# Perceiver layer on one core: the opening of cross attention moved into the last group of self attention

### What is the reference?

```python
x1 = ln(ln(x))
x2 = x1 + mha(x1, x1, causal=True)       # 16 heads, then an MLP with gelu
x3 = ln(x2)
x4 = x + x3 + mha(x3, ctx, causal=False) # the softmax runs over 1601 context rows
x5 = x4 + linear_attention(ln(x4))
out = x5 + shared_ffn(ln(x5)) + gated_expert_ffn(ln(x5))  # ternary weights, 8 experts

def mha(x, y, ...):
    xn, yn = ln(x, lnx), ln(y, lny)
    a = softmax(einsum(q(xn), k(yn)) * D ** -0.5)
    x_out = x + merge(a @ v(yn)) @ li1 + b
    return x_out + gelu(ln(x_out, ln3) @ li2 + b2) @ li3 + b3
```

### What was edited?

The opening's tiles and semaphores go into a class `Ahead`, which lives through self attention. The last group of self attention and its end have order lists of their own on each engine, in which the items of the opening stand between the stages: `query` and `turned` (batch 0's context) in the last group; `long`, `short`, `rest`, `rows` (the maximum pass) and `next` (batch 1's context) in the end. The opening uses 4 banks in place of a ring of 3. The turned contexts are copied by ScalarE, before by VectorE. The loads of the feed-forward weights stand behind the load of context 2, and their comparisons and ternaries stand one batch later. In the last stage six tiles and `act1` use the room of `ctx_T` and `q`.

```diff
...
-        def passes(engine, order, walk, between=lambda x: None):
+        LAST_ON_PE = """turn3 scores0 scores1 hid0 hid1 scores2 hid2 hid3 scores3 mlp turn_probs0 sums0 turn_probs1 sums1
+                        query0 query1 query2 query3 out0 turn_probs2 sums2 out1 turn_probs3 sums3 out2 out3 turned0 turned1 turnq"""
+        LAST_ON_ACT = """turn3 exp0 exp1 hid0 hid1 hid2 hid3 exp2 probs0 exp3 att0 probs1 att1 query0 query1 query2 query3
+                         probs2 att2 probs3 att3 turned0 turned1 turnq"""
+        LAST_ON_DVE = """shift0 shift1 normalise0 shift2 normalise1 shift3 moments4 normalise2 normalise3 means0 apply4 moments5
+                         variances0 apply5 start means1 query0 query1 query2 query3 moments3 turned0 turned1 variances1 long0 apply3"""
+        LAST_ON_POOL = "mask0 mask1 clear power4 mask2 mask3 centre0 power5 scale0 split0 centre1 power3"
+        END_ON_PE = """long0 long1 long2 turn3 long3 hid0 hid1 long4 hid2 long5 hid3 long6 long7 mlp next0 next1
+                       short0 short2 short4 short6 rest0 rest1 rows turnq"""
+        END_ON_ACT = "turn3 hid0 hid1 hid2 hid3 long0 long1 long2 long3 long4 long5 long6 long7 next0 next1 turnq"
+        END_ON_DVE = """long1 long2 long3 long4 long5 long6 long7 moments4 next0 next1 short0 short2 apply4 short4 moments5
+                        short6 rest0 rest1 rows apply5"""
+        END_ON_POOL = "scale1 split1 power4 power5"
+        AHEAD = ("query", "turned", "long", "next", "short", "rest", "rows")
+        ahead = w["ahead"]
+
...
+        def passes(engine, order, walk, last, end):
 
             walk(stages(" ".join(w for w in order.split() if w.startswith("item")), ("next",)), -1)
             walk(stages(order, ("this", "next")), 0)
             with engine.Fori(0, GROUPS - 2) as g:
                 walk(stages(order, ("before", "this", "next")), g + 1)
-            walk(stages(order, ("before", "this")), GROUPS - 1)
-            between(GROUPS)
-            walk(stages(order, ("before",)), GROUPS)
+            walk(named(last), GROUPS - 1)
+            walk(named(end), GROUPS)
 
...
+                ahead.place_max(sp, 0, 0)
...
+                        elif stage == "clear":
+                            pool.wait_ge(scored, GROUPS * pairs)
+                            pool.wait_ge(masked, x * pairs + 2)
+                            context.clear(pool)
+                        elif stage == "centre":
+                            context.centre(pool, p, p)
+                        elif stage == "scale":
+                            context.scale(pool, p, p)
+                        elif stage == "split":
+                            context.split(pool, p, p)
...
-                def context_of_0(x):
-
-                    pool.wait_ge(scored, GROUPS * pairs)
-                    pool.wait_ge(rstd_ready, GROUPS * NORMS - 2)
-                    context.clear(pool)
-                    context.normalise(pool, 0, 0)
-                    context.split(pool, 0, 0)
-
-                passes(pool, ON_POOL, walk, context_of_0)
-                context.normalise(pool, 1, 1)
+                passes(pool, ON_POOL, walk, LAST_ON_POOL, END_ON_POOL)
...
-                def context_of_both(x):
-                    context.means(dve, 0, 0)
-                    context.variances(dve, 0)
-                    context.means(dve, 1, 1)
-
-                passes(dve, ON_DVE, walk, context_of_both)
-                context.variances(dve, 1)
+                passes(dve, ON_DVE, walk, LAST_ON_DVE, END_ON_DVE)
...
@@ -724,9 +752,11 @@
                             act.wait_ge(q_turned, x)
                             act.activation(w["xqT"][:, bass.ds((x - 1) * GN, GN)], ps[:, TURN, :], ACT.Identity, scale=vec("a2_lnx_g"),
                                            bias=vec("a2_lnx_b")).then_inc(q_taken, 1)
+                        elif stage in AHEAD:
+                            ahead.raise_to_act(act, *item_of(stage, p))
...
+                        elif stage in AHEAD:
+                            if (stage, p) == ("query", 0):
+                                pe.wait_ge(shifted, GROUPS * pairs)
+                            ahead.put(pe, *item_of(stage, p))
...
+class Ahead:
+
+
+    BANKS = 4
...
+    def take(self, engine, item):
+
+        n = self.taken.get(engine, 0)
+        self.taken[engine] = n + slots(item)
+        return n, self.ps[:, n % self.BANKS, :], self.ps[:, (n + 1) % self.BANKS, :]
...
+    def put_scores(self, item, bank, beside, slot):
+
+        nc, kind, k = self.nc, item[0], item[1]
+        if kind == "rest":
+            for m in range(4):
+                last = nc.tensor.matmul(bank[:, TLAST * m:TLAST * m + TLAST], self.q_hi[0:CY, slot, P * (4 * k + m):P * (4 * k + m) + P],
+                                        self.ctx_T[0:CY, slot, LAST:LAST + TLAST], start=True, stop=True)
+            return last
+        t0, t1 = (0, 4) if kind == "long" else (4, PAIRS)
+        width = P * (t1 - t0)
+        for m in range(1 if kind == "long" else 2):
+            for r, b in enumerate((bank, beside)):
+                rows = slice(CY * r, CY * r + CY)
+                last = nc.tensor.matmul(b[:, width * m:width * m + width], self.q_hi[rows, slot, P * (k + m):P * (k + m) + P],
+                                        self.ctx_T[rows, slot, P * t0:P * t1], start=True, stop=True)
+        return last
...
+    def put(self, pe, kind, k):
+
+        n, bank, beside = self.take("pe", (kind, k))
+        free = n + slots((kind, k)) - self.BANKS
+        if free > 0:
+            pe.wait_ge(self.done, free)
+        if kind == "query":
+            for h in range(4):
+                last = self.nc.tensor.matmul(bank[:, P * h:P * h + P], self.w["query_fold"][:, 4 * k + h, :, :].rearrange("p u c -> p (u c)"),
+                                             self.w["xqT"][:, 0:2 * S], start=True, stop=True)
+        elif kind in ("turn", "next"):
+            x = 0 if kind == "turn" else 1
+            if k == 0:
+                pe.wait_ge(self.context.parts_ready, x * 2 + 2)
+            last = self.put_turn(k, bank)
+        elif kind == "rows":
+            pe.wait_ge(self.max_ready, 1)
+            last = self.nc.tensor.transpose(bank[0:H // 2, 0:P], self.neg_max[:, :], self.w["ident"][:, :])
+        else:
+            if (kind, k) == ("long", 0):
+                pe.wait_ge(self.done, n)
+            last = self.put_scores((kind, k), bank, beside, 0)
+        last.then_inc(self.filled, slots((kind, k)))
+        if kind in ("turn", "next") and k == 1:
+            pe.wait_ge(self.filled, n + 1)
+            pe.sem_inc(self.context.parts_turned, 1)
+
+    def raise_to_act(self, act, kind, k):
+
+        n, bank, beside = self.take("act", (kind, k))
+        if kind == "query":
+            act.wait_ge(self.filled, n + 1)
+            act.copy(self.new_queries(self.q_hi, k), bank.rearrange("p (h b s) -> p h b s", h=4, b=2)).then_inc(self.high_done, 1)
+        elif kind in ("turn", "next"):
+            act.wait_ge(self.filled, n + 1)
+            m, slot = (P * 8, P * (TJ - 8))[k], 0 if kind == "turn" else 1
+            act.copy(self.ctx_T[:, slot, P * 8 * k:P * 8 * k + m], bank.bitcast(F16)[:, 0:m]).then_inc(self.copied, 1)
+
+    def take_max(self, item, bank, beside, done):
+
+        reduce, part_max, k = self.nc.vector.tensor_reduce, self.part_max, item[1]
+        if item[0] == "long":
+            reduce(part_max[:, k, 0:1], bank, AX.X, ALU.max).then_inc(done, 1)
+            return reduce(part_max[:, k, 1:2], beside, AX.X, ALU.max)
+        if item[0] == "short":
+            two = lambda b: b.rearrange("p (k t) -> p k t", k=2)
+            reduce(part_max[:, k:k + 2, 2], two(bank), AX.X, ALU.max).then_inc(done, 1)
+            return reduce(part_max[:, k:k + 2, 3], two(beside), AX.X, ALU.max)
+        return reduce(part_max[:, 4 * k:4 * k + 4, 4], bank[:, 0:4 * TLAST].rearrange("p (k t) -> p k t", k=4), AX.X, ALU.max)
+
+    def maxima(self, dve, done, n):
+
+        dve.wait_ge(done, n)
+        self.nc.vector.tensor_reduce(self.neg_max[:, :], self.part_max[:, :, :], AX.X, ALU.max, negate=True).then_inc(self.max_ready, 1)
+
+    def take_on_vector(self, dve, kind, k):
+
+        n, bank, beside = self.take("dve", (kind, k))
+        if kind == "rows":
+            self.maxima(dve, self.done, n)
+        dve.wait_ge(self.filled, n + slots((kind, k)))
+        if kind in ("turn", "next"):
+            dve.wait_ge(self.copied, (0 if kind == "turn" else 2) + k + 1)
+            dve.sem_inc(self.done, 1)
+            return
+        if kind == "query":
+            dve.wait_ge(self.high_done, k + 1)
+            last = self.nc.vector.tensor_tensor(self.new_queries(self.q_lo, k), bank.rearrange("p (h b s) -> p h b s", h=4, b=2),
+                                                self.new_queries(self.q_hi, k), ALU.subtract)
+        elif kind == "rows":
```

(107 more changed lines are left out.)

79 lines of the change are left out of this document (44 added, 35 removed).

### What does the profiler show before the change?

The page is one execution under the profiler, slowest core; times in us unless marked ns, Lnnn a source line. Parts: engine busy times, 40 slices in busy tenths (PEclk is TensorE's granted clock), DMA queues, the critical chain, the costliest instruction groups (busy, mean ns, idle before and its releaser), DMA issues. The chain is left out here.

```text
span 1665.8 us, 26056 instructions
## 1 busy us (share of the span) xinstructions
PE 1464.1 (88%) x10425; PEld 708.0 (42%) x10425; DVE 1084.5 (65%) x2100; ACT 723.9 (43%) x868; POOL 522.6 (31%) x419
## 2 busy tenths in 40 slices
PE   4678786379899999999999999999999877889788
PEld 3345454223333333333333333333433434464647
DVE  8767875676865766656666575666654365767574
ACT  1445442125455455555555555545555211232334
POOL 5112213422553343423434233342430031303130
PEclk9989897689999999999999999999999997999899
DMA  7000000210110110110111011011100000000000
GB/s 124 1 1 1 0 0 21 57 36 21 36 37 21 36 37 21 37 46 22 26 46 37 21 36 38 19 36 46 34 16 3 15 0 7 1 14 1 7 1 14
DMA packets 53379, 40.44 MB, mean 24 GB/s; under 512 B 21128, under 2 KB 48400, under 8 KB 53264
## 3 DMA queue, kind: packets, MB, share of 16 engines
q1 hardware_dynamic: 51376, 38.83, 9.7%
q10 hardware_dynamic: 1888, 0.01, 0.1%
HBM read 21.65 MB, written 1.05 MB: 14 GB/s over the span
## 5 line engine op out<-in xcount | busy, mean ns | idle before, releaser
L1272 ACT ACTIVATE cross_expd<-banks 128x1024 f32<-128x1024 f32 x384 | 387.0, 1024 | 432.0 <-PE banks L1367 430.4
L1384 PE MATMUL banks<-cross_expd,keys 128*64 128x512 f32 (+1 forms) x1664 | 399.5, 603 | 6.8 <-ACT cross_expd L1272 1.0
L1367 PE MATMUL banks<-cross_q_hi,cross_ctx_T 64*128 64x512 f16 x1536 | 301.3, 379 | 5.9 <-DMA cross_q_hi<-cross_max_rows 5.5
L1132 DVE TENSOR_REDUCE cross_part_max<-banks 128x1 f32<-128x512 f32 x256 | 175.8, 687 | 196.4 <-PE banks L1330 195.8
L1367 PE MATMUL banks<-cross_q_lo,cross_ctx_T 64*128 64x512 f16 x1536 | 300.0, 377 | 0.0
L1384 PEld LDWEIGHTS banks<-cross_expd,keys 128*64 128x64 f32 (+1 forms) x1664 | 106.7, 136 | 184.9 <-issue 150.1
L884 POOL TENSOR_TENSOR keys<-keys,context_mean 128x832 f32<-128x832 f32 x32 | 50.6, 1582 | 398.5 <-DVE context_mean L912 398.5
L1133 DVE TENSOR_REDUCE cross_part_max<-banks 128x1 f32<-128x512 f32 x256 | 174.3, 681 | 0.0
L1330 PE MATMUL banks<-cross_ctx_T,cross_q_hi 64*128 64x512 f16 (+1 forms) x1024 | 153.5, 332 | 16.5 <-DVE cross_part_max L1132 6.4
L1137 DVE TENSOR_REDUCE cross_part_max<-banks 128x2 f32<-128x512 f32 x128 | 88.5, 691 | 69.4 <-PE banks L1330 66.8
L888 POOL TENSOR_TENSOR context_rstd<-context_var,minus_half 128x13 f32<-128x13 f32 x32 | 77.7, 2428 | 176.7 <-DVE context_var L918 176.7
(11 more groups left out here) (251 smaller groups left out, 2179.0 us busy)
## 6 DMA issues: line engine op xcount, KB each, us to landing
keys<-in_ctx SPq DMA_DIRECT2D x32, 384.0 KB
cross_q_hi<-keys SPq DMA_DIRECT2D x60, 128.0 KB, 2.4
cross_q_lo<-keys SPq DMA_DIRECT2D x60, 128.0 KB, 2.4
prep_x<-in_x SPq DMA_DIRECT2D x4, 256.0 KB, 4.3
li_a<-in_L_xattn_a_li_w SPq DMA_DIRECT2D x4, 256.0 KB, 4.3
attended<-in_L_ffn_expert_w SPq DMA_DIRECT2D x1, 1024.0 KB, 8.3
cross_q_hi<-cross_max_rows SPq DMA_DIRECT2D x64, 2.0 KB
fin_x<-in_x SPq DMA_DIRECT2D x4, 256.0 KB, 3.0
```

The lines of the kernel that those rows point to most:

```text
L1132: nc.vector.tensor_reduce(part_max[:, k, 0:1], bank, AX.X, ALU.max).then_inc(ring_done, 1)
L1272: act.activation(expd[:, e:e + 2, 512 * (j % 2):512 * (j % 2) + 512], two, ACT.Exp, scale=SCORE_SCALE / QUERY_SCALE).then_inc(exp_done, 1)
L1367: last = nc.tensor.matmul(ps[:, SCORE + 2 * k + r, :], ctx_T[rows, slot_of(i), at:at + P], q[rows, slot_of(i), 512 * half:512 * half + 512 ...
L1384: last = nc.tensor.matmul(ps[CY * half:CY * half + CY, SUM, :], ctx_n[0:m, slot_of(i), j, :], expd[0:m, k, 512 * half:512 * half + 512], s ...
```

### How long did it take before?

| what | value |
| --- | --- |
| median of 3 runs | 1668.34 us (1667.85 to 1670.63) |
| the profiled execution's own time | 1667.56 us |
| its span | 1665.8 us |
| busy: TensorE / VectorE / ScalarE / GpSimd | 88% / 65% / 43% / 31% |
| mean granted TensorE clock | 0.954 |
| TensorE busy by 40 slices, tenths | 4678786379899999999999999999999877889788 |

### What did the forecast say?

The prediction took TensorE to set the pace from the loop on, with the opening's work moved into self attention's idle time. Saving 31.1 - 6.5 = 24.6 us gave 1643.5 us, range 1636 to 1651.

### Faster or slower?

Run time went down by 1.4%.

The changed kernel took 1644.63 us (median of 4 runs, 1642.18 to 1649.80) against 1668.09 us for the kernel before (4 runs, the three named ahead and one more, 1667.78 to 1670.63): a ratio of 0.986 with a 95% interval of 0.9832 to 0.9888, or 23.5 us less. On a second chip it was 1644.49 against 1669.55 us, ratio 0.985 (0.9811 to 0.9888).

The account below looks back on a forecast made before the run.

Parts of the forecast that it names:

- whatever the loop's start gains, the end gains: Loop over batches: TensorE sets the pace, which is unchanged, so an earlier loop start brings the end equally earlier.
- the 4.10 us of hand-over between the blocks stay, so that 31.1 us go away: Between self attention and the loop: of 35.16 us only the 4.10 us hand-over stays, 31.1 us go.
- 6.5 us of the woven work lengthen self attention: End of self attention: of about 19 us VectorE work two thirds fit idle time, 6.5 us do not; last write some 315 us.
- 24.6 us: Whole kernel: the net saving, 31.1 us removed less 6.5 us by which self attention's last write slides.
- the later load of the weights counts for nothing: Cross attention: feed-forward load and comparisons only move from batches 0 to 2 to batches 1 to 3, counted as nothing.

### Why was the prediction right, and which of its terms were off?

The cause of the 23.5 us is that the work between self attention and the cross-attention loop left that place. Before, 35.16 us lay between the last write of self attention and the loop's first matmul; after, 0.77 us. The price is that self attention's last write comes 8.83 us later, counted from a mark in the last group ahead of all that was changed (ScalarE's making of `h3T`). The loop begins 25.56 us earlier and is as long as before (956.94 and 956.71 us).

- **That whatever the loop's start gains, the end gains.** This held up to the end of the loop, where the lead was 25.8 us. The last stage was 2.7 us longer in the profiled execution (367.63 against 364.89 us). A kernel with the same last stage but the maximum pass behind self attention took 363.70 us there, and the old last stage took 366.06 us when only GpSimd's list was cut at the boundary, so neither the last stage's code nor the room of its tiles sets the length by itself. It goes along with the granted clock of TensorE: over nine stretches of 40 us of the last stage the mean was 0.948 for 363.70 us, 0.939 for the 364.89 us, 0.933 for 366.06 us and 0.929 for the 367.63 us; what sets that clock was not tested.
- **That the 4.10 us of hand-over between the blocks stay, so that 31.1 us go away.** This step failed. Of the 4.10 us some 3.5 us were GpSimd's list: the rows of the trace before show GpSimd busy 3.26 us between 309 and 313 us, normalising context 1, and no block begins before all lists of the last one are done. With only the second half of that normalisation moved over the boundary in the old kernel, the gap fell from 4.10 to 0.63 us and the loop began 3.3 us earlier. In the changed kernel 0.77 us stay, so 34.4 us go away.
- **That 6.5 us of the woven work lengthen self attention.** The mechanism was right and the size too small: 8.83 us. On balance all of it belongs to the maximum pass. With contexts and queries woven as in the change, but the pass behind self attention, the last write came 78.09 us after the mark, 0.33 us earlier than in the kernel before. That is the difference of two effects that the prediction did not price: the woven contexts and queries put the last group's `h3T` 3.3 us later, and the stretch from the MLP's addition to the last write became 3.65 us shorter, where no context is normalised any more and VectorE's last apply fell from 3.76 to 1.11 us. Measured against that kernel the pass costs 9.16 us: 1.3 us up to `h3T` (one maximum ahead of the third normalisation), 3.3 us from there to the MLP's addition, 4.5 us behind it. Order, not only VectorE's work, makes the second part: moving the hidden matmuls ahead of one score item each on TensorE gave 1.7 us back, with VectorE's list unchanged.
- **That the two errors leave 24.6 us.** They had opposite signs, 3.3 us too little saved and 2.3 us too little paid, and nearly cancel: 25.6 us at the loop's start. The last stage then took back 2.7 us that the prediction had not foreseen, and 23.5 us were timed. So the mechanism was foreseen, but that the forecast came within 1.1 us of the measured time is in part luck.
- **That the later load of the weights counts for nothing.** Against the kernel before it holds, since the loop's length is the same. It is still a needed part of the change. Before, the weights landed during the opening (the loads took 4.8 to 8.3 us from issue to landing, and 27.7 us passed from the last issue to the loop); with the opening gone and the load left at the start of cross attention, the loop took 963.5 us, because VectorE waited 2.9 us for them in batch 0 and TensorE then waited for VectorE. Timed, that kernel was 4.0 us above the changed one on the same chip, with intervals that overlap.
- **What the woven parts are worth.** Of the 25.56 us by which the loop begins earlier, 16.88 us come without the woven pass, with the contexts, the queries, the fourth bank, ScalarE's copies and the boundary; of these only the boundary was measured by itself (3.3 us). Weaving the maximum pass too hides 17.8 us and costs 9.2 us, so it adds 8.7 us at the loop's start. At the end of the two traces 3.2 us of that were left, because the kernel with the pass behind self attention had the shorter loop (955.19 us) and last stage (363.70 us), and the timed intervals of the two kernels overlap.

The Trainium skill's page "Perfetto Trace Analysis", section "Optimization Strategy", says that where the most-contended engine changes over time, interleaving the regimes may help. The traces agree: VectorE rose from 28.66 us busy of 52 to 47.73 of 61 us in the woven stretch, and the loop began 25.56 us earlier.

### What carries over to other kernels?

Before counting a gap between two stages as fixed, look at which engine is still busy in it; here one engine's tail held all the others. When work is woven into in-order lists, price what each woven item delays behind it on every engine: here hiding 18 us of work cost 9 us. And when a stage is removed, look for what used its time as cover: here a load of weights had landed in it.

### What did the runs show of the hardware?

The stages that no edit touched varied more than some of the effects: ScalarE's making of `h3T` in the last group of self attention, ahead of all edits, began between 229.0 and 236.1 us in the eight traces. Differences of a few us are better read from stretches of the traces between two marks than from totals.

VectorE's apply of four tiles took 1.11 us in the changed kernel (at 316.59 us of its trace) and 3.76 us in the kernel before, where GpSimd centred context 1 at the same time. The timeline of the kernel before:

```profile
302.99 1.58 POOL L884 TENSOR_TENSOR keys<-keys,context_mean 128x832 f32<-128x832 f32 x1
303.06 3.76 DVE L469 TENSOR_SCALAR self_n<-self_x_group,self_mv_s,self_rstd_s 128x128 f32<-128x128 f32 x4 [1.12 <-POOL self_rstd_s L479]
304.65 1.57 POOL L886 TENSOR_TENSOR keys<-keys 128x832 f32<-128x832 f32 x1
```

The apply (L469) ends 0.6 us after the second of GpSimd's two operations. The change did not remove this meeting but moved it: in the changed kernel the apply of an earlier normalisation, which took 3.13 us in the kernel before beside another GpSimd operation, met the same two operations, now on context 0:

```profile
261.47 3.76 DVE L471 TENSOR_SCALAR self_xo<-self_xo,self_mv_s,self_rstd_s 128x128 f32<-128x128 f32 x4
261.63 1.61 POOL L922 TENSOR_TENSOR keys<-keys,context_mean 128x832 f32<-128x832 f32 x1
...
263.32 1.57 POOL L924 TENSOR_TENSOR keys<-keys 128x832 f32<-128x832 f32 x1
```

The Trainium skill's page "SBUF — State Buffer", section "Who interferes with whom", says that VectorE and GpSimd share a pair of ports and that one of them can block for a whole instruction of the other. These rows agree with it: VectorE was the one that took longer, while GpSimd's operations took 1.57 to 1.61 us in either trace.
